# Expert products of a routed feed-forward: two experts side by side in column tiles of 64, and seven half-size products for eight

**Profiler page.** One profiled execution on the slowest core, in us unless ns is written; L12 is line 12 of the kernel. 1 busy time (PEld: TensorE's weight loads), 2 busy tenths in 40 slices (PEclk: granted clock), 3 DMA queues, 4 the chain that ended last, 5 costly groups with the idle time before them and its releaser, 6 DMA issues.

```text
span 164.9 us, 1744 instructions
## 1 busy us (share of the span) xinstructions
PE 156.5 (95%) x591; PEld 84.6 (51%) x591; DVE 81.6 (50%) x217; ACT 45.6 (28%) x87; POOL 15.0 (9%) x46
## 2 busy tenths in 40 slices
PE   6669999999999999999999999999999999999990
PEld 6224444434544454445454555564646464788870
DVE  2023015806590639262935198093608460699871
ACT  0400244206331434134611550152205220610000
POOL 4000001000200020002020001010101010123310
PEclk9999999999999999999999999999999999999999
DMA  5899999999999999999999999599970303019976
GB/s 134 307 399 391 389 414 381 411 383 410 386 406 386 410 387 405 393 401 400 393 388 388 383 384 320 101 344 351 336 287 0 127 0 127 0 46 405 401 316 231
DMA packets 21256, 51.62 MB, mean 313 GB/s; under 512 B 1152, under 2 KB 1408, under 8 KB 20224
## 3 DMA queue, kind: packets, MB, share of 16 engines
q1 hardware_dynamic: 19808, 47.98, 78.7%
q10 hardware_dynamic: 1440, 3.54, 6.0%
HBM read 43.13 MB, written 8.39 MB: 312 GB/s over the span
## 4 chain that ended last, share of the span: by engine, by line
PE 90%; DMA 6%; SPq 1%; DVE 0%; issue 0%
PE ps_P L489 66%; PE ps_F L538 8%; DMA W_sb<-W_dram 6%; PE ps_P L538 5%; PE ps_B L504 5%; PE ps_B L538 3%; PE ps_B L514 2%; PE ps_B L522 1%; SPq L241 1%; DVE x_keep L462 0%; PE ps_F L562 0%; PE ps_F L572 0%; PE ps_F L568 0%
## 5 line engine op out<-in xcount | busy, mean ns | idle before, releaser
L489 PE MATMUL ps_P<-W_sb,A_T 128*128 128x512 f32 x256 | 115.3, 599 | 2.6 <-DMA W_sb<-W_dram 2.6
L489 PEld LDWEIGHTS ps_P<-W_sb,A_T 128*128 128x128 f32 x256 | 47.4, 191 | 57.4 <-issue 52.5
L170 DVE COPY M_sb<-ps_P 32x512 f32<-32x512 f32 x32 | 21.8, 682 | 46.1 <-PE ps_P L489 45.7
L170 ACT COPY M_sb<-ps_P 32x512 f32<-32x512 f32 x32 | 18.5, 578 | 34.7 <-PE ps_P L489 34.4
L175 DVE COPY M_sb<-ps_P 16x512 f32<-16x512 f32 x32 | 21.8, 682 | 0.7
L175 ACT COPY M_sb<-ps_P 16x512 f32<-16x512 f32 x32 | 18.5, 578 | 4.9 <-DVE x_keep L462 4.3
L306 POOL COPY M_now<-M_sb 128x512 f32 x16 | 9.8, 614 | 70.2 <-PE ps_F L538 49.5
L538 PE MATMUL ps_F<-GT,M_now 128*128 128x256 f32 x64 | 15.1, 379 | 0.0
L538 PEld LDWEIGHTS ps_F<-GT,M_now 128*128 128x128 f32 x64 | 12.2, 190 | 3.8 <-issue 2.4
L462 DVE TENSOR_TENSOR x_keep<-x_keep,ps_F 128x512 f32<-128x512 f32 x16 | 10.4, 684 | 0.5 <-PE ps_F L538 0.4
L538 PE MATMUL ps_P<-GT,M_now 128*128 128x256 f32 x40 | 9.3, 382 | 0.0
(11 more groups left out here) (55 smaller groups left out, 45.2 us busy)
## 6 DMA issues: line engine op xcount, KB each, us to landing
W_sb<-W_dram SPq DMA_DIRECT2D x31, 1024.0 KB, 14.1
x_keep<-x_dram SPq DMA_DIRECT2D x8, 1024.0 KB, 16.1
out_dram<-x_keep SPq DMA_DIRECT2D x10, 512.0 KB, 2.9
out_dram<-x_keep ACTq DMA_DIRECT2D x5, 512.0 KB, 5.2
W_sb<-W_dram SPq DMA_DIRECT2D x2, 256.0 KB, 3.9
W_sb<-W_dram SPq DMA_DIRECT2D x1, 512.0 KB, 6.8
B_sb<-B_dram SPq DMA_DIRECT2D x1, 512.0 KB, 14.1
A_T<-A_dram ACTq DMA_DIRECT2D x1, 384.0 KB, 4.7
```

What stands on the lines that cost most here:

```text
L170: return copy(M_sb[Q * i:Q * i + Q, blk * NA + 2 * j + odd_adapter, :], ps_P[n][Q * j:Q * j + Q, :])
L489: last = nc.tensor.matmul(ps_P[s % BANKS][:], A_T[s % 2][:, kk, :], W_sb[m % W_BUFFERS][:, k, :], start=(kk == 0), stop=(kk == K - 1))
```

**Old kernel.**

- time, median of 3: 167.09 us (166.68 to 167.42)
- the profiled execution: 166.64 us, span 164.9 us
- TensorE busy: 156.5 us (95%), granted clock 1.00 in every stretch
- VectorE busy: 81.6 us (50%)
- ScalarE busy: 45.6 us (28%)
- expert products, share of the chain: 66%
- W chunks, 31 whole ones: 1,024 KB each, 14.1 us from issue to landing
- DMA, 20 to 100 us: 380 to 400 GB/s
- VectorE's routing of two sequences, sum of its lines: 4.7 us

**Computes.**

```
Bx   = einsum('bni,bri->bnr', x, B[ids])                    # x 8 x 256 x 1024, rank 16
cond = einsum('bnr,bor->bno', Bx, A[ids])
w_e  = softmax of the two largest of cond @ gate_w, as a row over 8 experts
out  = x + einsum('bseo,bse->bso', einsum('bsh,eho->bseo', cond, expert_w), w_e)
```

**Modification.** The work is cut into eight units of two experts and 512 output columns. In a unit the two experts sit side by side on TensorE: each product has four adapters (64 rows of the result) and 256 columns, and goes to its own column tile of 64. A^T W of a unit is a 2 x 2 by 2 x 2 product of quarters (adapters in halves, contraction in halves, columns in halves). Units 0 and 1 do its eight quarter products. Units 2 to 7 do seven (P1 to P7) with sums: S1 to S4 of A are made once, T1 to T4 of W are made by VectorE in each unit, in place in the W buffers, from quarters of 128 x 2,048; four results (P1, U2, P7, U4) are copied out by ScalarE in between, and VectorE adds the four parts C11 to C22 into C_sb. ScalarE copies all row pieces from C_sb into M_sb (in the last unit VectorE does half of them). P4 of a unit comes after P1 of the next. W buffers: seven, of 1 MB; W is laid out by the host so that each quarter is contiguous in a partition. A row of A repeats adapter 0 of its half, so that both experts' four adapters are a slice.

```diff
+    products = []
+    for u in range(UNITS):
+        if not fast(u):
+            products += [(u, q) for q in range(4)]
+        else:
+            products += [(u, "P1")] + ([(u - 1, "P4")] if fast(u - 1) else [])
+            products += [(u, "P3"), (u, "P2"), (u, "P6"), (u, "P7"), (u, "P5")]
+    products.append((LAST, "P4"))
...
+    released = []
+    for u in range(UNITS):
+        released += [(u, q) for q in ((R22, R12, R11, R21) if fast(u) else (R11, R12, R22, R21))]
+    buffer_of, landed_at, had_before, uses = {}, {}, {}, [0] * W_BUFFERS
+    for n, (u, q) in enumerate((u, q) for u in range(UNITS) for q in range(4)):
+        had_before[u, q] = released[n - W_BUFFERS] if n >= W_BUFFERS else None
+        buffer_of[u, q] = n if n < W_BUFFERS else buffer_of[had_before[u, q]]
+        uses[buffer_of[u, q]] += 1
+        landed_at[u, q] = uses[buffer_of[u, q]] * DMA
+    last_reader = {R11: "P5", R12: "P7", R22: "P6", R21: "P4"}
...
+        C_sb = sb("C_sb", [P, 2, NW])
+        M_sb = sb("M_sb", [P, BLOCKS * NA, NW])
+        M_now = [sb(f"M_now{q}", [P, NW]) for q in range(2)]
...
+        ps_X, ps_Y, ps_Z, ps_W = (bank(name, [P, NW]) for name in ("ps_X", "ps_Y", "ps_Z", "ps_W"))
+        ps_F = [bank(f"ps_F{n}", [P, NW]) for n in range(2)]
+        ps_B = bank("ps_B", [P, NW])
+        ps_L = bank("ps_L", [P, NW])
...
+        def copy_rows(engine, copy, copied, before, u, ah, parities):
+            for name in (("C11", "C12") if ah == 0 else ("C21", "C22")):
+                engine.wait_ge(part_made, part_at(u, name))
+            for odd in parities:
+                for j in range(2):
+                    last = copy(*rows_from(1 - odd, u, ah, j))
+            last.then_inc(copied, 1)
+            engine.wait_ge(copied, before + 2 * ah + 1)
+            for odd in parities:
+                for j in range(2):
+                    last = copy(*first_rows_from(odd, u, ah, j))
+            last.then_inc(copied, 1)
...
+                had = had_before[u, q]
+                if had is not None:
+                    v, p = had
+                    if fast(v):
+                        sp.wait_ge(product_done, done_at[v, last_reader[p]])
+                        if p == R22:
+                            sp.wait_ge(W_sums, sums_at(v, "T4"))
+                    else:
+                        sp.wait_ge(product_done, done_at[v, p])
+                n = buffer_of[u, q]
+                sp.dma_start(W_sb[n][:].rearrange("p k e n -> p (k e n)"), W[4 * u + q]).then_inc(W_landed[n], DMA)
...
+            for u in range(2, UNITS):
+                load_W(u, R11)
+                if BxT_duo(u - 1) is not None:
+                    for d in range(DUO):
+                        load_x(BxT_duo(u - 1) + d)
+                for q in (R12, R22, R21):
+                    load_W(u, q)
...
+            for u in range(FIRST_FAST, UNITS):
+                if sums_duo(u) is not None:
+                    for d in range(DUO):
+                        copy_BxT(sums_duo(u) + d)
+                copy_chain(u, "P1")
+                copy_rows_of(u - 1, 0)
+                copy_rows_of(u - 1, 1)
+                copy_chain(u, "U2")
+                if g_duo(u) is not None:
+                    for d in range(DUO):
+                        copy_GT(g_duo(u) + d)
+                store_final(u - 1, "end")
+                copy_chain(u, "P7")
+                copy_chain(u, "U4")
+                if sums_duo(u) is not None:
+                    exps(sums_duo(u))
+                store_final(u, "mid")
+            copy_rows_of(LAST, 0)
+            copy_rows_of(LAST, 1)
...
+                A_sum(S1, low[:, :, 1], high[:, :, 1], ALU.add)
+                A_sum(S3, low[:, :, 0], low[:, :, 1], ALU.subtract)
+                dve.wait_ge(A_sums, 1)
+                A_sum(S2, S1[:], low[:, :, 0], ALU.subtract)
+                dve.wait_ge(A_sums, 3)
+                A_sum(S4, high[:, :, 0], S2[:], ALU.subtract)
...
+            def sum_T1(u):
+                W_here(u, R12)
+                dve.wait_ge(product_done, done_at[u, "P1"])
+                subtract(W_of(u, R11), W_of(u, R12), W_of(u, R11))
+            def sum_T3(u):
+                W_here(u, R22)
+                dve.wait_ge(W_sums, sums_at(u, "T1"))
+                subtract(W_of(u, R12), W_of(u, R22), W_of(u, R12))
+            def sum_T2(u):
+                dve.wait_ge(product_done, done_at[u, "P3"])
+                dve.wait_ge(W_sums, sums_at(u, "T3"))
+                subtract(W_of(u, R22), W_of(u, R22), W_of(u, R11))
+            def sum_T4(u):
+                dve.wait_ge(product_done, done_at[u, "P2"])
+                dve.wait_ge(W_sums, sums_at(u, "T2"))
+                subtract(W_of(u, R21), W_of(u, R21), W_of(u, R22))
+            def C_part(u, name):
+                ah, nh = int(name[1]) - 1, int(name[2]) - 1
+                if u:
+                    dve.wait_ge(rows_copied, (u - 1) * ROW_STEPS + 2 * ah + 2)
+                return C_sb[:, ah, nh * N:(nh + 1) * N]
+            def part_sum(u, name, acc, tile):
+                nc.vector.tensor_tensor(C_part(u, name), acc, tile[:], ALU.add).then_inc(part_made, 1)
+            def part_C11(u):
+                dve.wait_ge(product_done, done_at[u, "P2"])
+                dve.wait_ge(chain_copied, chain_at(u, "P1"))
+                part_sum(u, "C11", ps_Y[:, 0:N], P1_sb)
+            def parts_C22_C12(u):
+                dve.wait_ge(chain_copied, chain_at(u, "U4"))
+                part_sum(u, "C22", P7_sb[:], U4_sb)
+                part_sum(u, "C12", ps_Z[:, 0:N], U4_sb)
+            def part_C21(u):
+                dve.wait_ge(product_done, done_at[u, "P4"])
+                part_sum(u, "C21", ps_W[:, 0:N], U2_sb)
...
+            logits_sums()
+            for u in range(FIRST_FAST, UNITS):
+                if fast(u - 1):
+                    parts_C22_C12(u - 1)
+                sum_T1(u)
+                if fast(u - 1):
+                    part_C21(u - 1)
+                add_window(u - 1, "end")
+                sum_T3(u)
+                sum_T2(u)
+                part_C11(u)
+                sum_T4(u)
+                add_window(u, "mid")
+                if sums_duo(u) is not None:
+                    route(sums_duo(u))
+            parts_C22_C12(LAST)
+            copy_rows(dve, nc.vector.tensor_copy, last_rows, 0, LAST, 0, range(1, 2))
+            part_C21(LAST)
+            copy_rows(dve, nc.vector.tensor_copy, last_rows, 0, LAST, 1, range(1, 2))
...
+            def tile_product(acc, lhs, u, q, k, e, start, stop, goes_on=False):
+                return nc.tensor.matmul(acc[e * T:(e + 1) * T, 0:N], lhs[:, e:e + FOUR, :].rearrange("p a r -> p (a r)"),
+                                        W_sb[buffer_of[u, q]][:, k, e, :], start=start, stop=stop, skip_group_check=goes_on,
+                                        tile_position=(0, e * T))
...
+            def product(u, name, acc, lhs, q, start=True):
+                for k in range(HALF):
+                    for e in range(PAIR):
+                        part = tile_product(acc, lhs(k), u, q, k, e, start and k == 0, k == HALF - 1, not start)
+                        if k == HALF - 1:
+                            made[0] += 1
+                            part.then_inc(product_done, 1)
+                assert made[0] == done_at[u, name]
+            def product_P1(u):
+                here(u, R11)
+                if fast(u - 1):
+                    pe.wait_ge(chain_copied, chain_at(u - 1, "U4"))
+                else:
+                    pe.wait_ge(part_made, part_at(u - 1, "C12"))
+                product(u, "P1", ps_X, lambda k: A_T[:, k, 0], R11)
+            def product_P3(u):
+                here(u, R22)
+                pe.wait_ge(A_sums, 4)
+                pe.wait_ge(part_made, part_at(u - 1, "C12" if fast(u - 1) else "C22"))
+                product(u, "P3", ps_Z, lambda k: S4[:, k], R22)
+            def product_P2(u):
+                here(u, R21)
+                pe.wait_ge(part_made, part_at(u - 1, "C11"))
+                product(u, "P2", ps_Y, lambda k: A_T[:, HALF + k, 0], R21)
+            def product_P6(u):
+                pe.wait_ge(W_sums, sums_at(u, "T2"))
+                pe.wait_ge(chain_copied, chain_at(u, "P1"))
+                product(u, "P6", ps_X, lambda k: S2[:, k], R22, start=False)
+            def product_P7(u):
+                pe.wait_ge(part_made, part_at(u - 1, "C21"))
+                product(u, "P7", ps_W, lambda k: S3[:, k], R12)
+            def product_P5(u):
+                pe.wait_ge(chain_copied, chain_at(u, "U2"))
+                product(u, "P5", ps_X, lambda k: S1[:, k], R11, start=False)
+            def product_P4(u):
+                pe.wait_ge(W_sums, sums_at(u, "T4"))
+                pe.wait_ge(chain_copied, chain_at(u, "P7"))
+                product(u, "P4", ps_W, lambda k: A_T[:, HALF + k, 1], R21, start=False)
...
+            for u in range(FIRST_FAST, UNITS):
+                product_P1(u)
```

(232 more changed lines are left out.)

179 lines of the change are left out of this document (80 added, 99 removed).

**Effect.** Run time went up by 3.2%.

The changed kernel takes 172.76 us (median of 4, 171.39 to 173.26) where the kernel before, beside it, takes 167.18 us: a ratio of 1.0325, 95% interval 1.0259 to 1.039. The profiled execution took 173.26 us with a span of 171.4 us.

A forecast was written before the change was run, and what follows sets the result against it. TensorE was taken as the bound: an eighth less in six units removes 10.3 us, waits ahead of P6 cost about 9 us, so the final products start some 1.3 us sooner: 165.8 us, range 162.3 to 169.5.

The forecast's parts named there:

- The saving of an eighth of six units: TensorE, units 2 to 7: one eighth fewer products, 1.72 us less in each of six units, 10.3 us in all.
- the walk through the units: TensorE ahead of P6 in the six fast units: waits for VectorE's serial work counted unit by unit, about 9 us.
- counted at 1.74 us: TensorE: time assumed for one half-size product, with two 64-column tiles running side by side.
- The waits for W sums: TensorE ahead of P6: waits of 3.6, 1.3, 1.1, 0, 0.7 and 2.1 us, about 9 us.
- the estimated 2.28 us: VectorE: time of one 2,048-element W sum, with four of them taking 9.1 us per unit.
- the 5% loss feared in tiling: TensorE: strongest slower case, tiled product 1.81 us and each W sum 0.1 us longer, ending at 168.5 us; slower 0.32.
- VectorE's round in units three and four: VectorE: its whole round, near 16.4 us, sets the pace in those two units.
- just fit: ScalarE: sixteen row copies of 0.58 us per unit, 9.3 us, claimed to fit only just.
- W transfers stayed ahead: W loads: claimed to stay ahead of the work; no size given.
- the outer finals kept their pace: TensorE, end of the kernel: the eleven outer finals were to keep their 1.73 us.

**Why the prediction was wrong.**

The forecast was 165.8 us, 1.3 us under the 167.09 us known for the kernel before; measured were 172.76 us, 5.6 us above the kernel before beside it (167.18 us).

**Main cause.** The saving of an eighth of six units, 10.3 us, was spent twice. First, VectorE's W sums and ScalarE's row copies each nearly fill a unit's round, and TensorE stood 6.2 us for the sums; with the lower clock behind the first of these waits and with short restarts, that used up the saving. Second, the first of the finals inside the units waited 4.15 us for its piece of M, which GpSimd staged behind two slow copies of B, and then ran at half the clock for another 2 us. This second part is the loss: with M staged ahead of the last two B copies, and nothing else changed, the kernel took 166.72 us instead of 172.76 us, a ratio of 0.9965 to the kernel before.

**Where the excess lies.** The stretch from the first fast unit to the outer finals should have been 94.3 us and was 112.6 us. Of the 18.3 us, 6.2 us are waits for W sums, 4.15 us the wait for M, 3.95 us products at a lower clock behind these waits (2.71 and 2.65 us for 1.73 us, 3.78 us for 1.73 us), 0.5 us a W transfer; the remaining 3.5 us fit the restarts after work of another shape or a wait, up to 0.2 us each. Against the kernel before the stretch is 8.0 us longer; it also began 1.3 us sooner, which the forecast did not count.

**The step that failed** was the walk through the units. It said that ahead of P6 TensorE "has only P4, P3, P2 (5.2 us, in the first fast unit 3.5) and the small products to do", listed waits ahead of P6 alone, and put that of the fourth unit at 0 us. In that unit a final stands ahead of P6. It has a helper, GpSimd, and the prediction never asked when it would be ready: the final waited 4.15 us for its piece of M and ran 2.05 us longer behind the wait. In the kernel before, VectorE's long operations read PSUM and a B copy took 0.29 us. Now VectorE reads two SBUF tensors for 2.3 us at a time, and the mean B copy takes 1.33 us: the slow ones ended 0.15 us after the sum beside them.

**What the sum left out.** The lower clock, 3.95 us, and the restarts, about 3.5 us. The waits were foreseen, and each product was still counted at 1.74 us. That the clock made the products behind the first wait slow is shown by executions in which it was 1.00 there: with the row copies halved and M staged early, P6 took 1.95 us behind a wait of 3.32 us. Idle products in that wait went with a clock of 1.00 too, but since the clock also stayed up without them, their effect is not shown.

**Right in kind, too large.** The waits for W sums were put at 9 us (3.6, 1.3, 1.1, 0, 0.7, 2.1) and measured 6.2 us (2.83, 1.24, 0.76, 0, 0.23, 1.12). A W sum took 2.31 us for the estimated 2.28 us, a tiled product 1.73 us for the counted 1.74 us; the 5% loss feared in tiling did not come. VectorE's round in units three and four was put at 16.4 us, though its named terms add up to 15.5 us; these units took 16.7 us each. The 166.72 us with M staged early lie within 1 us of the forecast, but that is luck: waits put 2.8 us too high stood against the clock and the restarts, which were not counted.

**Right, but half read.** That ScalarE's row copies "just fit" held in the changed kernel, where no product waited for ScalarE, and yet they were a second limit. With half of each W sum left out and M staged early, the kernel gained only 1 us on early staging alone (165.67 us), because P5 then waited 5.1 us for a copy behind 10.1 us of rows. With half of each row left out instead it took 166.12 us, with both halved 158.95 us. Only there is the saving seen.

**The rest.** W transfers stayed ahead but for 0.5 us; the outer finals kept their pace.

**What to carry to other kernels.**

Before counting an arithmetic saving on one engine, write down the round of every helper engine for the same unit; where two come out within a microsecond of each other, shortening one shows little (0.6 and 1.05 us here, 7.8 us for both), and halving each, then both, tells what lies under them. For each product, ask which engine prepares its operand, what stands ahead of it in that engine's program, and what that engine shares with another. A wait of TensorE can cost more than its length: behind 2.83 us of standing two products took another 1.9 us here, though with half of each row copy left out 3.32 us cost nothing more in the profiled execution. Before calling a remedy for it shown, look at every execution's clock, and not only at the profiled one's.

**What the runs showed of the hardware.**

A GpSimd copy from SBUF that took 0.29 us took 1.62 and 2.44 us beside VectorE's subtraction of two SBUF tensors, and ended 0.15 us after it in each case; with sums of half length a smaller copy, 0.20 us alone, took 1.19 us. The Trainium skill, page "SBUF — State Buffer", section "SBUF: two separate sides", says that VectorE with two SBUF inputs and a GpSimd operation that reads SBUF contend for a shared pair of ports, an exclusive lock that the one that starts first holds for its whole instruction. The trace agrees in that each copy ended only after the sum beside it; the first copy began after its sum (94.93 and 94.11 us), while for the second the recorded starts (96.64 and 96.65 us) are too near to tell which came first.

TensorE's granted clock went from 1.00 to its lower level around stands of 2.83 us and 4.15 us (1.2 instead of 2.4 GHz: 0.50 in the final behind the second), and stayed at 1.00 after 1.24 us. Other kernels of this case show that the length of the stand alone does not tell: with half of the rows copied later on ScalarE it fell at a stand of 1.93 us and stayed up at one of 2.24 us, and with half of each row left out it stayed up at 3.32 us in the profiled execution.

Two products in column tiles of 64, with different moving data, ran side by side without loss: sixteen records of 256 columns took 1.73 us, as eight at full width do.
